# A two-layer decoder on one core: which engine issues the loads of w1 and w2, and when

### Which function is being tuned?

```python
x = norm(x + L0_attn(x))
x = norm(x + L0_xattn(ctx, x))
x = norm(x + L0_ffn(x))                 # FP4-quantized weights gate, up, down
# L1_attn
y_ar = softmax(causal(q @ k.T * scale)) @ v          # v = x
e  = v[:, :, 1:, :] - y_ar[:, :, :-1, :]             # x shifted by one token
ma = tril(qa @ ka.T)
x = norm(x + merge(y_ar) @ Wp.T + b + merge(shift(ma @ e)) @ Wp.T + b)
# L1_xattn
x1 = norm(x + attn(x, ctx) @ Wo + bo)
ff = relu(x1 @ W1 + b1) @ W2 + b2                    # w1: 256x1024, w2: 1024x256
x = norm(x1 + ff)
x = norm(x + fp6_linear(x, weight) + bias)           # L1_ffn, FP6-quantized
```

### What does the change do?

SyncE's stage f0_down and its entry in the table are taken out. The waits and the two loads stand now in ScalarE's turn_last, behind its copy of p_f. In the table of orders SyncE's later places move up by one; the orders of all engines are otherwise the same. The rest of the diff folds lines of the table anew.

```diff
-    SP=dict(l0_project=(0, 1, 2, 3, 13, 18, ...), x1_mask=(4, 7, 8, 14, ...), l1_turn_x=(5, 10, 11, 15, ...),
-        x1_scores=(6, 12, 17, ...), f0_down=9, f1_norm=(16, 23, ...)),
+    SP=dict(l0_project=(0, 1, 2, 3, 12, 17, ...), x1_mask=(4, 7, 8, 13, ...), l1_turn_x=(5, 9, 10, 14, ...),
+        x1_scores=(6, 11, 16, ...), f1_norm=(15, 22, ...)),
...
-            def f0_down(i, b):
-                if i + b == 0:
-
-                    for key in ("p_gu5", "p_gu4", "p_gu3", "p_gu2", "p_dn3", "p_f"):
-                        wait_full(sp, None, key)
-                    load("w1", w_1[:, :, :], by_rows(w1))
-                    load("w2", w_2[:, :, :], by_rows(w2))
-
...
-            table = {"l0_project": l0_project, "f0_down": f0_down, "l1_turn_x": l1_turn_x, "x1_mask": x1_mask,
+            table = {"l0_project": l0_project, "l1_turn_x": l1_turn_x, "x1_mask": x1_mask,
                      "x1_scores": x1_scores, "f1_norm": f1_norm}
...
             def turn_last(i, b):
                 copy(None, "p_f", w_f[:, :, :], lambda t: rows2(t[:, :]))
+                for key in ("p_gu5", "p_gu4", "p_gu3", "p_gu2", "p_dn3", "p_f"):
+                    wait_full(act, None, key)
+                act.dma_start(w_1[:, :, :], w1.rearrange("(k p) n -> p k n", p=P)).then_inc(came["w1"], 16)
+                act.dma_start(w_2[:, :, :], w2.rearrange("(k p) n -> p k n", p=P)).then_inc(came["w2"], 16)
```

More of the change, by code:

```diff
@@ L70 @@
 ORDER_AT = dict(
[L71 to L125, removed]
+    PE=dict(l0_project=(0, 7, 34, 39, 69, 215, 243, 279, 324, 443, 470, 504, 544, 670, 691, 723), v_bias=1, l0_v=(2,
+        3, 11, 12, 186, 199, 233, 265, 391, 423, 441, 488, 615, 664, 681, 719), warm5=4, warm7=5, l0_lat=(6, 32, 38,
+        67, 208, 242, 275, 323, 433, 463, 500, 542, 669, 688, 721, 755), x0_kv=(8, 42, 61, 80, 133, 162, 262, 286,
+        353, 384, 479, 524, 567, 602, 710, 757), warm6=9, cproj_bias=10, l0_latent=(13, 37, 45, 72, 216, 248, 281,
+        329, 439, 472, 503, 549, 674, 697, 726, 768), warm11=14, l0_scores=(15, 41, 52, 74, 225, 259, 284, 333, 448,
+        484, 505, 559, 676, 703, 728, 773), warm3=16, turn_up0=17, warm13=18, warm9=19, x0_mix=(20, 59, 75, 98, 144,
+        251, 285, 318, 368, 478, 511, 555, 594, 709, 731, 764), warm4=21, l0_mix0=(22, 47, 60, 81, 230, 266, 292, 339,
+        456, 491, 516, 563, 682, 711, 735, 782), l0_mix2=(23, 48, 64, 82, 232, 268, 294, 340, 458, 492, 518, 564, 686,
+        713, 737, 784), l0_mix1=(24, 49, 65, 83, 231, 267, 293, 341, 457, 493, 517, 565, 683, 712, 736, 783),
+        warm2=25, l0_mix3=(26, 50, 66, 84, 234, 269, 295, 342, 459, 495, 519, 566, 687, 714, 738, 785), warm12=27,
+        turn_up2=28, l0_spread=(29, 53, 62, 86, 236, 271, 297, 345, 464, 497, 522, 568, 690, 716, 740, 787),
+        turn_up1=30, warm0=31, wo_bias=33, l0_value=(35, 54, 70, 88, 238, 272, 300, 346, 467, 499, 523, 570, 693, 718,
+        742, 789), warm8=36, turn_down1=40, l0_out=(43, 58, 73, 91, 241, 274, 302, 350, 469, 501, 526, 575, 696, 720,
+        745, 790), warm1=44, warm10=46, x0_turn_x=(51, 63, 78, 97, 245, 278, 306, 356, 473, 506, 531, 582, 704, 725,
+        750, 794), x0_project=(55, 68, 85, 99, 247, 280, 308, 361, 475, 508, 534, 585, 705, 727, 753, 795),
+        turn_last=56, x0_attend=(57, 71, 89, 101, 249, 282, 311, 364, 477, 510, 536, 591, 708, 729, 759, 797),
+        f0_turn_x=(76, 87, 108, 130, 264, 301, 334, 378, 494, 528, 554, 605, 730, 744, 778, 813), f0_up=(77, 94, 123,
+        140, 270, 303, 336, 381, 496, 530, 556, 607, 732, 748, 781, 816), f0_up2=(79, 90, 125, 137, 277, 305, 337,
+        382, 502, 532, 561, 608, 733, 752, 786, 817), f0_turn_h=(92, 105, 139, 160, 288, 312, 351, 396, 513, 545, 573,
+        621, 746, 761, 798, 827), f0_turn_h2=(93, 104, 138, 158, 289, 313, 352, 395, 514, 548, 572, 620, 747, 763,
+        799, 828), f0_down=(95, 106, 142, 163, 298, 314, 354, 401, 520, 550, 576, 623, 749, 765, 800, 830),
+        f0_down2=(96, 107, 143, 164, 299, 315, 355, 405, 521, 552, 577, 625, 751, 766, 801, 831), l1_turn_x=(100, 114,
+        152, 178, 304, 325, 366, 417, 525, 557, 589, 633, 756, 775, 812, 837), l1_project=(102, 118, 154, 184, 307,
+        331, 369, 421, 527, 562, 596, 636, 758, 777, 819, 841), l1_scores=(103, 121, 157, 192, 309, 348, 377, 437,
+        529, 569, 606, 639, 762, 792, 826, 843), l1_mix0=(109, 127, 166, 201, 316, 357, 385, 444, 537, 578, 611, 646,
+        769, 802, 833, 850), l1_mix1=(110, 131, 167, 203, 320, 359, 387, 445, 539, 580, 613, 647, 771, 804, 834, 852),
+        l1_mix2=(111, 128, 168, 202, 317, 358, 386, 446, 538, 579, 612, 648, 770, 803, 835, 853), x1_keys=(112, 126,
+        185, 196, 310, 349, 397, 440, 535, 574, 610, 643, 767, 793, 829, 863), l1_mix3=(113, 132, 169, 204, 321, 360,
+        388, 447, 540, 581, 614, 649, 772, 805, 838, 854), l1_ma=(115, 136, 173, 218, 328, 343, 393, 429, 553, 586,
+        634, 654, 788, 807, 839, 865), l1_spread=(116, 135, 172, 207, 326, 363, 389, 449, 543, 584, 617, 652, 774,
+        808, 844, 857), l1_value=(117, 145, 174, 212, 327, 365, 394, 451, 546, 587, 618, 653, 776, 810, 846, 859),
+        l1_back=(119, 149, 176, 214, 330, 370, 398, 453, 551, 590, 626, 656, 780, 815, 851, 864), x1_values=(120, 146,
+        194, 223, 338, 367, 404, 476, 547, 588, 622, 677, 779, 811, 860, 862), l1_ma_value=(122, 153, 180, 226, 332,
+        373, 400, 455, 558, 593, 637, 659, 791, 818, 858, 873), l1_out=(124, 161, 183, 228, 335, 376, 403, 461, 560,
+        595, 640, 662, 796, 825, 861, 876), x1_turn_x=(129, 170, 193, 235, 344, 383, 407, 466, 571, 599, 650, 673,
+        806, 840, 866, 882), x1_project=(134, 175, 198, 237, 347, 390, 413, 468, 583, 604, 655, 675, 809, 842, 868,
+        886), x1_scores=(141, 179, 211, 246, 362, 399, 416, 471, 592, 619, 658, 692, 814, 856, 874, 889),
+        x1_mix0=(147, 188, 219, 254, 371, 408, 424, 480, 597, 628, 665, 698, 820, 869, 879, 896), x1_mix2=(148, 189,
+        220, 255, 372, 409, 426, 482, 598, 630, 666, 700, 821, 871, 880, 898), x1_mix1=(150, 190, 221, 256, 374, 410,
+        425, 481, 600, 629, 667, 699, 822, 870, 884, 897), x1_mix3=(151, 191, 222, 257, 375, 411, 427, 483, 601, 631,
+        668, 701, 823, 872, 885, 899), x1_spread=(155, 187, 224, 260, 379, 412, 434, 486, 603, 635, 672, 706, 824,
+        867, 887, 901), x1_value=(156, 195, 227, 261, 380, 415, 438, 487, 609, 638, 678, 707, 832, 875, 890, 902),
+        x1_out=(159, 197, 229, 263, 392, 419, 442, 489, 616, 641, 679, 715, 836, 878, 892, 904), x1_turn_h=(165, 206,
+        239, 276, 402, 422, 450, 498, 624, 645, 685, 722, 845, 883, 895, 907), x1_up2=(171, 210, 252, 287, 414, 430,
+        452, 509, 632, 657, 694, 739, 848, 891, 903, 909), x1_up=(177, 209, 250, 283, 406, 428, 454, 507, 627, 651,
+        689, 734, 847, 888, 900, 908), x1_down=(181, 213, 253, 290, 418, 431, 462, 512, 642, 660, 695, 741, 849, 893,
+        905, 910), x1_down2=(182, 217, 258, 296, 420, 435, 465, 515, 644, 661, 702, 743, 855, 894, 906, 911),
+        f1_turn_x=(200, 240, 273, 319, 432, 460, 485, 533, 663, 680, 717, 754, 877, 912, 913, 916), f1_out=(205, 244,
+        291, 322, 436, 474, 490, 541, 671, 684, 724, 760, 881, 914, 915, 917)),
@@ new lines @@
+    DVE=dict(quant_up0=0, columns=1, round_up0=2, v_bias=3, quant_up1=4, l0_rope=(5, 18, 22, 40, 160, 185, 214, 254,
+        341, 363, 394, 431, 530, 544, 569, 605), round_up1=6, cproj_bias=7, x0_kv=(8, 25, 38, 64, 106, 131, 202, 223,
+        281, 309, 377, 417, 454, 479, 574, 604), quant_up2=9, l0_scores=(10, 24, 30, 48, 171, 200, 220, 266, 352, 380,
+        399, 447, 536, 553, 575, 621), l0_peaks=(11, 23, 32, 50, 175, 199, 221, 265, 354, 381, 400, 446, 538, 552,
+        578, 617), round_up2=12, quant_down0=13, l0_inv=(14, 28, 36, 58, 180, 208, 228, 272, 362, 388, 407, 452, 543,
+        561, 585, 624), x0_mix=(15, 35, 52, 73, 115, 191, 222, 250, 289, 375, 403, 443, 471, 558, 577, 609),
@@ L158 @@
         187, 227, 253, 349, 370, 391, 434, 531, 541, 571, 606, 704, 733, 734, 735)),
-    ACT=dict(l0_project=(0, 3, 17, 19, 44, 159, 178, 208, 240, 335, 354, 382, 414, 512, 531, 555), l0_v=(1, 2, 4, 5, 135,
-        145, 173, 204, 295, 322, 333, 377, 471, 507, 524, 552), l0_latent=(6, 18, 26, 43, 158, 188, 207, 243, 331,
-        362, 379, 417, 515, 537, 557, 589), l0_exp0=(7, 22, 31, 46, 164, 193, 210, 250, 340, 369, 384, 427, 518, 546,
-        560, 597), l0_exp1=(8, 24, 35, 48, 165, 194, 211, 251, 341, 371, 389, 426, 520, 545, 561, 599), l0_exp2=(9,
-        21, 34, 52, 166, 192, 214, 247, 343, 370, 390, 424, 522, 542, 563, 596), turn_up0=10, l0_exp3=(11, 23, 33, 51,
-        167, 195, 212, 248, 342, 372, 387, 425, 523, 547, 564, 595), l0_copy1=(12, 27, 41, 54, 171, 198, 217, 255,
-        345, 374, 393, 429, 527, 549, 568, 604), l0_copy0=(13, 29, 40, 53, 169, 197, 218, 254, 346, 375, 394, 430,
-        526, 548, 567, 606), l0_spread=(14, 30, 38, 57, 172, 200, 219, 257, 351, 378, 396, 433, 530, 551, 569, 607),
```

(80 more changed lines are left out.)

### What does the profiler show before the change?

How to read it: one execution, slowest core, us unless ns; L and a number is a source line. 1 busy time by engine, 2 the same in 40 slices (tenths; PEclk the granted TensorE clock), 3 DMA queues, 4 the chain that set the end, 5 groups by cost and what they waited for, 6 DMA issues and landing times.

```text
span 911.9 us, 29501 instructions
## 1 busy us (share of the span) xinstructions
PE 831.5 (91%) x11904; PEld 657.0 (72%) x11910; DVE 717.0 (79%) x1619; ACT 635.3 (70%) x2507; POOL 306.0 (34%) x554
## 2 busy tenths in 40 slices
PE   4899979599999979999999999999999999899994
PEld 4566667478877857778886877778877777678783
DVE  5898998467688869786779888786886997985856
ACT  3358567468877646897688664987888648689862
POOL 1133341122343434212435433222362443412334
PEclk9999999889999999999999999999999999999998
DMA  9400000300100000000000000001000000000000
GB/s 336 151 14 5 2 7 17 102 19 16 38 12 10 1 19 1 25 23 25 5 17 26 8 14 25 5 22 29 2 28 11 9 6 4 13 8 8 3 8 17
DMA packets 24440, 24.87 MB, mean 27 GB/s; under 512 B 2304, under 2 KB 22640, under 8 KB 24176
## 3 DMA queue, kind: packets, MB, share of 16 engines
q1 hardware_dynamic: 24304, 22.98, 7.8%
HBM read 18.80 MB, written 2.10 MB: 23 GB/s over the span
## 4 chain that ended last, share of the span: by engine, by line
PE 49%; DVE 24%; ACT 11%; issue 5%; POOL 4%; DMA 3%; SPq 3%; DVEq 0%; POOLq 0%; ACTq 0%
PE bank L1433 26%; PE s_tile L1433 17%; ACT prob L911 8%; DVE low L1206 3%; DVE rope_ L1198 2%; DVE ma_ L1342 2%; DVE stats L1144 2%; PE bank L1548 2%; PE bank L1651 2%; POOL rstd L768 2%; PE s_tile L1651 1%; DVE q_top L1088 1%; DMA next_<-x_ 1%; DVE y_ L1159 1%; DVE q_ L1105 1%
## 5 line engine op out<-in xcount | busy, mean ns | idle before, releaser
L911 ACT ACTIVATE prob<-s_tile,low 128x128 f32<-128x128 f32 x768 | 271.7, 407 | 37.6 <-DVE low L1206 37.4
L911 ACT ACTIVATION_READ_ACCUMULATOR prob<-s_tile,low 128x1 f32 x768 | 190.4, 248 | 0.0
L1206 DVE TENSOR_REDUCE low<-s_tile 128x4 f32<-128x512 f32 x192 | 121.2, 682 | 36.2 <-PE s_tile L1433 35.4
L766 POOL TENSOR_TENSOR var_eps<-mean_var,rsq 128x1 f32<-128x1 f32 x144 | 31.7, 220 | 272.0 <-DVE mean_var L1146 271.8
L768 POOL TENSOR_TENSOR rstd<-var_eps,rsq 128x1 f32<-128x1 f32 x144 | 86.4, 600 | 11.3
L842 ACT ACTIVATE probT<-bank 128x512 f32<-128x512 f32 x119 | 67.1, 623 | 10.2 <-PE bank L1651 9.8
L756 POOL TENSOR_TENSOR xb_<-x_,rowt 128x256 f32<-128x256 f32 x80 | 60.3, 758 | 36.7 <-ACT x_ L960 27.5
L1651 PEld LDWEIGHTS bank<-cst,prob 32*128 32x128 f32 x1904 | 53.5, 137 | 17.3 <-issue 7.2
L1144 DVE BATCH_NORM_STATS2 stats<-y_ 128x6 f32<-128x256 f32 x144 | 61.6, 427 | 5.0
L1651 PE MATMUL bank<-cst,prob 32*128 32x32 f32 x1904 | 60.7, 223 | 5.1 <-DVE y_ L1159 1.7
L960 ACT ACTIVATE x_<-y_,shift,rstd 128x256 f32<-128x256 f32 x64 | 40.9, 642 | 30.0 <-POOL shift L774 24.2
(11 more groups left out here) (272 smaller groups left out, 2151.9 us busy)
## 6 DMA issues: line engine op xcount, KB each, us to landing
xtin<-in_xT SPq DMA_DIRECT2D x16, 128.0 KB, 2.3
next_<-in_x SPq DMA_DIRECT2D x16, 128.0 KB, 4.5
ct_<-in_ctxT SPq DMA_DIRECT2D x16, 128.0 KB, 4.1
w<-in_w SPq DMA_DIRECT2D x2, 1024.0 KB, 7.8
out<-x_ SPq DMA_DIRECT2D x16, 128.0 KB, 1.7
next_<-x_ SPq DMA_DIRECT2D x16, 127.0 KB
rowt<-in_rows SPq DMA_DIRECT2D x1, 1664.0 KB, 8.7
w<-in_gate_up SPq DMA_DIRECT2D x2, 512.0 KB, 7.0
```

Source lines behind the costliest of these rows:

```text
L766: pool.tensor_tensor(var_eps[:, b:b + 1], mean_var[:, b, 1:2], rsq[:, 0:1], ALU.add) .then_inc(eps_in, 1)
L911: ins = act.activation(prob[:, r, c * P:(c + 1) * P], bank[r][:, c * P:(c + 1) * P], ACT.Exp, bias=low[:, b, at0:at0 + 1], accum_out=sums[ ...
L1206: dve.tensor_reduce(low[:, b, 4 * r:4 * r + 4], rows4(src[:, :]), AX_X, ALU.max, negate=True)\
```

### What were the times without the change?

| what | value |
| --- | --- |
| time, median of 3 runs | 913.14 us (912.43 to 914.28) |
| span of the profiled execution | 911.9 us |
| TensorE (PE) busy | 831.5 us, 91% |
| VectorE (DVE) busy | 717.0 us, 79% |
| ScalarE (ACT) busy | 635.3 us, 70% |
| first matmul that reads w1 | at 200.5 us |
| DMA busy share, 75 to 95 us | 0.03 |
| TensorE busy and granted clock, 173 to 184 us | 0.56 of 11.0 us, 0.68 |
| TensorE busy, 184 to 260 us | 73.78 of 76.0 us |
| L1433, 32 matmuls (128*32) into a bank, at 169.15 us | 1.08 us |
| the same form at 183.77 us | 1.94 us |
| out<-x_, 128 KB, issue to landing, median | 1.7 us |
| next_<-in_x, 128 KB, issue to landing, median | 4.5 us |
| next_<-x_ (L703), time of the issue itself | 0.58 to 5.04 us, median 0.64 |

### What was predicted before the run?

The prediction took the shifted copy, queued behind w1 and w2 on SyncE and holding e_ and TensorE, as the bound: 913.1 - 9.6 - 0.9 + 0.5 = 903.1, plus 0.3 us for small waits: 903.4 us, range 901.0 to 907.0.

### What happened to the run time?

The kernel needs nearly the same time, 0.3% less.

The changed kernel takes 911.60 us (median of 20 runs, 909.33 to 914.12), the kernel before 914.15 us (median of 20 runs, 912.24 to 917.77). The ratio is 0.997 with a 95% interval of 0.9958 to 0.9981: faster by 2.6 us, where 9.7 us were forecast. The time lies outside the range.

The account below looks back on a forecast made before the run.

Parts of the forecast that it names:

- That the loads stood in the copy's way, and that moving them helps: First group, SyncE: w1 and w2, issued straight ahead of the shifted copy, delay it; moved, e_ starts 8.7 to 10.5 us earlier.
- The copy's time: issue plus 1.7 to 4.5 us, after a 128 KB store and a 128 KB load: Shifted copy before e_: issued about 169.4, 0.6 us of issue, there between 171.7 and 174.5; 9.6 us off in the sum.
- The clock's return, 0.9 us: TensorE's product behind the wait: no fall to granted clock 0.68, so 1.08 us in place of 1.94, giving back 0.9 us.
- ScalarE's cost of 0.3 to 0.5 us for the two issues: ScalarE behind its copy to w_f: two issues of some 0.9 us, less 0.60 us idle, leave 0.3 to 0.5 us.
- The new place of the loads, from 85 to 93 us, is free: The 2 MB move from about 85 to 93 us, where only one 64 KB mask load ran; no cost counted.
- The earlier start is carried to the end: Behind 184 us TensorE is busy 73.8 of 76 us and orders stay, so e_'s gain should last; 0.3 us allowed for small waits.

### Why was the prediction wrong: a copy of 8.1 us counted as 2.3 to 5.1 us?

The main cause: the copy of x_, shifted by one row, to next_ (what VectorE's e_ waits for, and TensorE behind it) takes 8.1 us with the two loads out of its way. In the kernel before it was 12.72 us on the chain, so only 4.6 us of that could go with the loads, and 1.0 us more with their issue. The forecast took nearly the whole wait of e_, 10.5 us, for queueing. With all sixteen of these copies cut into 112 and 15 rows the changed kernel took 896.24 us in place of 911.60 us, and the wait was gone.

- **That the loads stood in the copy's way, and that moving them helps.** Right. With the loads issued earlier, e_ started 6.07 us sooner, and TensorE's idle time there fell from 10.4 to 4.7 us. With the copy cut into 112 and 15 rows in both kernels, moving the loads was worth 8.1 us (904.30 to 896.24 us): the forecast's 9.7 us is near what the move is worth to a copy that is not slow by itself.
- **The copy's time: issue plus 1.7 to 4.5 us, after a 128 KB store and a 128 KB load.** The step that failed. The copy was priced by two DMAs of nearly its size, but of 128 rows; its own time to landing stands in no view of the DMAs. It moves 127 rows, and the trace before already showed that it is slow: when it ran alone it moved 23 to 26 GB/s for about 6.7 us, while the loads of w1 and w2 moved at about 400 GB/s. Cut into 112 and 15 rows it landed in 2.1 us. The Trainium skill, "DMA: Bandwidth & Descriptors", in "Why a DMA increments its semaphore by 16 and not by 1", says that a copy uses the largest number of engines up to 16 that divides the outer size, and that 127 partitions come down to one. The trace agrees, with 6.7 us of one engine's time in a transfer of about that length. The term was 9.6 us in the sum and came out at 5.7 us.
- **The clock's return, 0.9 us.** Missed. TensorE still idled 4.7 us, the granted clock between 168 and 184 us was 0.79 against 0.78 before, and the product behind the wait took 1.93 us, as before (1.94 us). It took 1.08 us only where the wait was gone altogether.
- **ScalarE's cost of 0.3 to 0.5 us for the two issues.** Too high. They took 0.43 and 0.49 us but ran beside its copies, and its idle time ahead of the next instruction stayed 0.60 us.
- **The new place of the loads, from 85 to 93 us, is free.** Missed. TensorE stood still for 1.45 us at 89 us in the middle of a series of equal matmuls, with no semaphore to wait for, as the last of the 2 MB came in. With the loads at 122 us, from either engine, the gap was not there; with them at 84 us it was there in all three kernels profiled, with 1.45, 1.45 and 0.32 us. From 84 to 122 us the changed kernel lost 1.2 us against the kernel before. That an instruction fetch was held up by the loads would fit, but it is only argued: no row shows TensorE waiting for one.
- **The earlier start is carried to the end.** Right for most of it, but a store that waits behind another of the slow copies landed 8.76 us after its issue in place of 7.55 us. The long value was seen again (8.79 us) when ScalarE issued the loads 38 us later, and the short one (7.54 us) when SyncE issued them at 122 us. But with ScalarE's loads early and only the second shifted copy cut in two it was short again (7.54 us). So it is not the place of the loads alone; it may go with the number of DMAs that SyncE's queue has issued before, and the mechanism stays open. Cutting that one copy made the kernel 9.5 us faster, of which 6.5 us were won between the first shifted copy and the one ahead of the store. The lead was still there at the end, so this wait does not take back what is won ahead of it.
- **Which engine issues the loads.** It is not what counts. Issued by SyncE at 122 us the kernel took 910.15 us, by ScalarE at the same place 911.13 us, by ScalarE at 82 us 911.60 us. The Trainium skill says in "DMA: Bandwidth & Descriptors", "Issuing engines are not separate DMA queues", that DMAs of all issuing engines run on the same 16 DMA engines; the closeness of the first two times agrees.

In sum: 5.7 us won at e_, less 1.2 us of the gap and 1.2 us of the store, is 3.3 us. The two profiles lose another 1.1 us behind the store and 0.5 us up to the end, for which no cause is shown. Between the medians 2.6 us were measured, with a 95% interval of about 1.7 to 3.8 us.

### What carries over to other kernels?

Before a wait for a DMA is put down to what stands ahead of it in the queue, take the DMA's own time from a place where it runs alone: its GB/s and its share of the DMA engines' time tell how many engines carry it. A copy of 127 rows, as one shifted by a row has, was slow by itself here, and cutting all sixteen of them into a multiple of 16 rows (112) and a rest (15) was worth 15 us, against the 2.6 us of moving the loads. And a bulk load that has been moved out of one wait should be looked for in its new place, in idle time of engines that wait for no event.

### What did the runs show of the hardware that I had not expected?

- 127 KB from SBUF to SBUF took 8.1 us as one DMA of 127 rows, and 2.1 us as 112 rows with 15 rows beside them.
- What is issued behind such a copy pays too: a 128 KB store landed after 7.5 to 8.8 us behind the whole copy and after 1.8 us behind the cut one. Which of the two long values it took changed with what SyncE had issued before.
- A wait of 4.7 us cost TensorE as much clock in the product behind it as one of 10.4 us: 1.93 and 1.94 us, against 1.08 us with no wait.
- 2 MB of loads at 84 us, at 300 to 460 GB/s, went with a stop of TensorE of 0.32 to 1.45 us at their end in three kernels, with no semaphore to wait for; the same loads at 122 us went with none.
